# Reciprocal square roots of the query and key norms moved from VectorE to POOL, with a reordered opening

## The edit

The chain for `rn` of pairs 1 to 7 is split: VectorE clamps and scales the sums (the factor `sm` enters as exp(-2 log) before the root) and writes the seed, POOL does ten further operations, and VectorE waits for them after `divide`, `o_low` and `split_xm`. Pair 0 keeps the chain on VectorE. The statistics of the residual write their result directly, without a copy and a gate. In the opening the order of loads changes, and five matmuls without use (`dummies`) run before the first transposes and eight after instead of seven after. TensorE waits for the projection's low weights (`s_wp`) just before the projection. The first pass takes two of ScalarE's exponentials earlier.

```diff
-WARM = (10, 7)
+WARM = (10, 5, 8)
...
+            sp.dma_start(col[:, :], cols).then_inc(l_col, 16)
             load_x(0)
-            sp.dma_start(wada[:, 0, 2 * C:4 * C], wada_in[:, 0, 2 * C:4 * C]).then_inc(l_ada, 16)
...
-            act.dma_start(col[:, :], cols).then_inc(l_col, 16)
+            act.dma_start(wada[:, 0, 2 * C:4 * C], wada_in[:, 0, 2 * C:4 * C]).then_inc(l_ada, 16)
...
+            def norm_roots(at):
+
+                src, dst = n2[:, :, :], rn[:, :, :]
+                t0, t1 = (nt[:, i, :].rearrange("p (b h) -> p b h", b=2) for i in range(2))
+                pool_tt, pool_ts = nc.gpsimd.tensor_tensor, nc.gpsimd.tensor_scalar
+                n2_ready.wait(pool, at, 0)
+                pool_tt(t0, dst, dst, ALU.mult).then_inc(roots.sem, 1)
+                roots.wait(pool, at, -8)
+                pool_tt(t0, t0, src, ALU.mult).then_inc(roots.sem, 1)
+                roots.wait(pool, at, -7)
+                pool.sem_inc(pool_gate, 1)
+                pool_ts(t1, t0, RSQRT_B / RSQRT_K, RSQRT_K * RSQRT_K, ALU.add, ALU.mult).then_inc(roots.sem, 1)
+                roots.wait(pool, at, -6)
+                pool_tt(t1, t1, t0, ALU.mult).then_inc(roots.sem, 1)
...
+                pool_ts(t0, t0, -0.5, 1.5, ALU.mult, ALU.add).then_inc(roots.sem, 1)
+                roots.wait(pool, at, 0)
+                pool_tt(dst, dst, t0, ALU.mult).then_inc(rn_ready.sem, 1)
...
+                if stage < 3 and not general:
+                    norm_roots(at.ahead(1))
...
-            def stats(at, n):
+            def stats(pair, n):
...
-                link(last, gate=True)
+                link(last)
                 for b in range(2):
-                    last = nc.vector.bn_aggr(aggr[:, b, :], bn[:, b, :])
-                link(last)
-                return nc.vector.tensor_copy(stat[n][:, bass.ds(at.times(2), 2), :], aggr[:, :, :])
+                    last = nc.vector.bn_aggr(stat[n][:, 2 * pair + b, :], bn[:, b, :])
+                return last
...
                 if n < NPAIR - 1:
                     link(norm_sums(after, 1))
+                    link(scaled_norms())
+                    flat = [a[:, :, :].rearrange("p b h -> p (b h)") for a in (n2, rn)]
+                    nc.vector.tensor_scalar(flat[1].bitcast(i32), flat[0].bitcast(i32), -0.5, RSQRT_SEED, ALU.mult, ALU.add).then_inc(n2_ready.sem, 1)
...
+                if n > 0:
+                    o_low(before, 1)
+                if 0 < n < NPAIR - 2:
+                    split_xm(zero(n + 2), xm_ready, xm_hi_ready, xm_lo_ready, False)
...
                 if n < NPAIR - 1:
-                    factors = {1: (0, 8, B), NPAIR - 3: (1, 0, 4)}.get(n)
-                    norms(None, factors, s_rstd1 if n == 1 else None, between if n > 0 else None)
+                    rn_ready.wait(dve, after, 0)
                     for b in range(2):
                         qk_norm(after, b)
...
                 if 0 < stage < 3:
                     vst_ready.wait(pe, after)
+                    pe.wait_ge(s_wp, 1)
                     for b in range(2):
                         proj(before, b)
...
             pe.wait_ge(l_cst, 16)
+            dummies(WARM[1], b_s[1])
             transposes(zero(), xhat_ready, t_done)
-            dummies(WARM[1], b_s[1])
+            dummies(WARM[2], b_s[1])
...
-            pe.wait_ge(s_wp, 1)
             with pe.Fori(1, NPAIR - 3) as i:
```

More of the change, by code:

```diff
@@ L37 @@
 COND_LEAST = -80.0
+SCALE_LEAST = -30.0
 RSQRT_SEED, RSQRT_K, RSQRT_B, RSQRT_A = 1596036944.0, 0.79757808, -2.15341810, 2.08493620
@@ L122, in block_kernel @@
         one_more = sb("one_more", [P, KT])
-        sm_row = sb("sm_row", [P, H])
+        inv_sq = sb("inv_sq", [P, 2 * H])
         ok = sb("ok", [P, P + H])
@@ L127, in block_kernel @@
         bn = sb("bn", [P, 4, 6])
-        aggr = sb("aggr", [P, 2, 2])
         stat = [sb("stat1", [P, B, 2]), sb("stat2", [P, B, 2])]
@@ L187, in block_kernel @@
         s_warm, s_one_more = sem("s_warm"), sem("s_one_more")
+        s_iones = sem("s_iones")
         s_half, s_halfhi, s_halflo = sem("s_half"), sem("s_halfhi"), sem("s_halflo")
@@ L202, in block_kernel @@
         qkt_done, qk_hi_ready, qk_ready = flow("qkt_done", 2), flow("qk_hi_ready", 2), flow("qk_ready", 2)
+        n2_ready, rn_ready, roots = flow("n2_ready"), flow("rn_ready"), flow("roots", 9)
         v_done, vst_ready, vm_ready = flow("v_done"), flow("vst_ready"), flow("vm_ready", 2)
@@ L250, in _ @@
             sp.dma_start(wq_raw[:, :, 2 * C:], wqkv_in[:, :, 2 * C:]).then_inc(l_v, 16)
+            sp.dma_start(row[:, ROW_SML:], rows[ROW_SML:].partition_broadcast(P)).then_inc(l_sml, 16)
             load_x(2)
-            sp.dma_start(row[:, ROW_SML:], rows[ROW_SML:].partition_broadcast(P)).then_inc(l_sml, 16)
             sp.dma_start(mask_t[:, :], maskT).then_inc(l_mask, 16)
@@ L385, in body @@
                     o_high(before, 1)
+                if stage == 0:
+                    exps(at, 1, 0, general)
                 if stage < 3:
@@ L393, in body @@
                     v_out(after)
-                exps(at, 1, 0, general)
+                if stage > 0:
+                    exps(at, 1, 0, general)
                 values_out(at, 0)
@@ L486, in _ @@
             act.wait_ge(s_sml, 1)
-            nc.scalar.activation(sm_row[:, :], sm_row[:, :], ACT.Exp).then_inc(s_sm, 1)
+            nc.scalar.activation(inv_sq[:, 0:H], inv_sq[:, 0:H], ACT.Exp, scale=-2.0).then_inc(s_sm, 1)
             squares(zero(), 1)
@@ L509, in normalise @@
                                         ALU.mult).then_inc(xhat_ready.sem, 1)
+            def norm_roots(at):
[11 more added lines that the diff above has]
+                pool_tt(t1, t1, t0, ALU.mult).then_inc(roots.sem, 1)
+                roots.wait(pool, at, -5)
+                pool.sem_inc(pool_gate, 1)
+                pool_ts(t1, t1, RSQRT_A, None, ALU.add).then_inc(roots.sem, 1)
+                roots.wait(pool, at, -4)
+                pool_tt(dst, dst, t1, ALU.mult).then_inc(roots.sem, 1)
+                roots.wait(pool, at, -3)
+                pool_tt(t0, dst, dst, ALU.mult).then_inc(roots.sem, 1)
+                roots.wait(pool, at, -2)
+                pool_tt(t0, t0, src, ALU.mult).then_inc(roots.sem, 1)
+                roots.wait(pool, at, -1)
+                pool.sem_inc(pool_gate, 1)
+                pool_ts(t0, t0, -0.5, 1.5, ALU.mult, ALU.add).then_inc(roots.sem, 1)
+                roots.wait(pool, at, 0)
+                pool_tt(dst, dst, t0, ALU.mult).then_inc(rn_ready.sem, 1)
             def v_pad(at, b):
@@ L566, in body @@
                     maxima(at, 1)
+                    if stage < 3:
+                        norm_roots(at.ahead(1))
                 if stage < 3:
@@ L597, in _ @@
             nc.gpsimd.memset(vm[:, :, :, :], 1.0).then_inc(s_vones, 1)
+            nc.gpsimd.memset(inv_sq[:, H:2 * H], 1.0).then_inc(s_iones, 1)
             nc.gpsimd.memset(o[:, :], 0.0).then_inc(s_zero, 1)
@@ L687, in rsqrt @@
                 return step(lambda dst, src, tmp: dve_stt(dst, tmp[1], 1.5, dst, ALU.add, ALU.mult))
-            def stats(at, n):
+            def stats(pair, n):
                 for b in range(2):
-                    last = nc.vector.bn_stats(bn[:, b, :], x1[:, bass.ds(at.times(2, b), 1), :])
-                link(last, gate=True)
+                    last = nc.vector.bn_stats(bn[:, b, :], x1[:, 2 * pair + b, :])
+                link(last)
                 for b in range(2):
-                    last = nc.vector.bn_aggr(aggr[:, b, :], bn[:, b, :])
-                link(last)
-                return nc.vector.tensor_copy(stat[n][:, bass.ds(at.times(2), 2), :], aggr[:, :, :])
+                    last = nc.vector.bn_aggr(stat[n][:, 2 * pair + b, :], bn[:, b, :])
+                return last
             def stats_x(n):
@@ L746, in norm_sums, with scaled_norms @@
                 return nc.vector.tensor_reduce(n2[:, b, :], sq[:, b, :].rearrange("p (h d) -> p h d", d=D), AX.X, ALU.add)
+            def scaled_norms():
+                return nc.vector.scalar_tensor_tensor(n2[:, :, :], n2[:, :, :], 1e-24, inv_sq[:, None, :].to_broadcast([P, 2, 2 * H]),
+                                                      ALU.max, ALU.mult)
             def norms(last, beside=None, beside_ready=None, between=None):
@@ L756, in norms @@
                     tasks.append(variances(*beside)[1])
-                link(nc.vector.tensor_scalar(flat[0], flat[0], 1e-24, None, ALU.max))
+                link(scaled_norms())
                 link(rsqrt(*tasks, between=between))
-                last = nc.vector.tensor_tensor(rn[:, :, 0:H], rn[:, :, 0:H], sm_row[:, None, :].to_broadcast([P, 2, H]), ALU.mult)
-                link(last)
                 if beside_ready:
@@ L805, in body @@
                     link(norm_sums(after, 1))
+                    link(scaled_norms())
+                    flat = [a[:, :, :].rearrange("p b h -> p (b h)") for a in (n2, rn)]
```

(28 more changed lines are left out.)

## The program it belongs to

```python
ada = (silu(cond_BD) @ Wada.T + bada).reshape(Bs, 1, 6, Cx)
gamma1, gamma2, scale1, scale2, shift1, shift2 = [ada[:, :, i, :] for i in range(6)]
def attn(xin):
    q, k, v = heads(xin @ Wqkv.T + qkv_bias)
    sm = exp(minimum(scale_mul_log, log(100.0)))
    qn = q / maximum(norm(q, axis=-1, keepdims=True), 1e-12) * sm
    kn = k / maximum(norm(k, axis=-1, keepdims=True), 1e-12)
    p = softmax(einsum('bhqd,bhkd->bhqk', qn, kn) + attn_bias, axis=-1)
    return merge(einsum('bhqk,bhkd->bhqd', p, v)) @ Wproj.T + bproj
x = x + attn(_ln(x) * (scale1 + 1.0) + shift1) * gamma1
h = gelu_tanh((_ln(x) * (scale2 + 1.0) + shift2) @ Wfc1.T + bfc1)
x = x + (h @ Wfc2.T + bfc2) * gamma2
```

## The kernel as it stood

| what | value |
|---|---|
| median of 3 runs | 230.83 us (230.44 to 231.66) |
| profiled execution, its span | 231.72 us, 229.9 us |
| TensorE, VectorE, ScalarE, POOL busy | 93%, 76%, 61%, 45% |
| passes from the first product of a pass with the values to the next, from 48.00 us | 13.05, 13.01, 13.56, 14.00, 13.36 us |
| TensorE, VectorE, POOL busy in the pass of 13.01 us | 12.78, 10.20, 7.30 us |
| the same in the pass of 14.00 us | 13.00, 12.05, 7.30 us |
| granted TensorE clock from 41.8 to 48.0 us; in the passes after | 0.72; 1.00 |

### Profiler output for the unedited kernel

One profiled execution on the slowest core, in us unless ns is written; L12 is line 12 of the kernel. 1 busy time (PEld: TensorE's weight loads), 2 busy tenths in 40 slices (PEclk: granted clock), 3 DMA queues, 4 the chain that ended last, 5 costly groups with the idle time before them and its releaser, 6 DMA issues.

```text
span 229.9 us, 6151 instructions
## 1 busy us (share of the span) xinstructions
PE 213.3 (93%) x2249; PEld 194.1 (84%) x2249; DVE 174.4 (76%) x480; ACT 140.8 (61%) x329; POOL 104.0 (45%) x96
## 2 busy tenths in 40 slices
PE   6798988799999999989998989999999999999993
PEld 5685776778888988868797879999999999999992
DVE  3879599677777798899894676998655699655575
ACT  2456799488998989888988783525252525252300
POOL 3250813318275572915137531844364444353473
PEclk9799999799999999999999999999999999999999
DMA  6999065000000000000000053001010101010102
GB/s 213 309 381 380 22 187 188 0 3 0 0 1 1 0 0 0 3 0 4 0 4 0 3 225 143 0 3 47 0 46 0 46 0 46 0 46 3 47 1 94
DMA packets 6613, 14.05 MB, mean 61 GB/s; under 512 B 848, under 2 KB 2992, under 8 KB 6464
## 3 DMA queue, kind: packets, MB, share of 16 engines
q1 hardware_dynamic: 6016, 13.18, 16.1%
q10 hardware_dynamic: 576, 0.62, 0.9%
HBM read 11.67 MB, written 2.13 MB: 60 GB/s over the span
## 4 chain that ended last, share of the span: by engine, by line
PE 66%; DVE 19%; ACT 5%; issue 5%; POOL 2%; DMA 1%; DVEq 0%; ACTq 0%; POOLq 0%
PE bank L1014 48%; PE bank L1083 5%; PE bank L1068 3%; PE bank L1091 3%; PE bank L1054 3%; PE bank L1004 2%; DVE n L746 2%; DVE o_lo L791 2%; DMA col<-in_cols 1%; ACT wada L335 1%; DVE qm_lo L776 1%; PE bank L1097 1%; DVE o L785 1%; DVE bn L704 1%; ACT o_hi L349 1%
## 5 line engine op out<-in xcount | busy, mean ns | idle before, releaser
L363 ACT ACTIVATE prob<-bank,col 128x256 f32<-128x256 f32 x64 | 26.7, 472 | 44.0 <-PE bank L1014 44.0
L499 POOL TENSOR_TENSOR hid_lo<-prob,hid_hi 128x512 fp32r<-128x512 f32 x16 | 20.9, 1320 | 47.9 <-DVE hid_hi L925 47.9
L1014 PE MATMUL bank<-xm_hi,w_hi 128*128 128x256 f32 x128 | 36.7, 287 | 0.2
L1014 PE MATMUL bank<-w_hi,hid_hi 128*128 128x256 f32 x128 | 36.3, 283 | 0.0
L1014 PE MATMUL bank<-xm_hi,w_lo 128*128 128x256 f32 x128 | 35.9, 280 | 0.0
L1014 PE MATMUL bank<-xm_lo,w_hi 128*128 128x256 f32 x128 | 35.9, 280 | 0.0
L1014 PE MATMUL bank<-w_lo,hid_hi 128*128 128x256 f32 x128 | 35.7, 279 | 0.0
L1014 PE MATMUL bank<-w_hi,hid_lo 128*128 128x256 f32 x128 | 35.7, 279 | 0.0
L925 DVE CAST hid_hi<-prob 128x512 fp32r<-128x512 f32 x32 | 17.6, 568 | 12.5 <-PE bank L1014 12.2
L1014 PEld LDWEIGHTS bank<-xm_hi,w_hi 128*128 128x128 f32 x128 | 24.1, 188 | 1.0 <-issue 1.0
L300 ACT ACTIVATE xm<-bank,mod 128x128 f32<-128x128 f32 x64 | 24.3, 469 | 0.3 <-PE bank L1004 0.3
(11 more groups left out here) (139 smaller groups left out, 562.3 us busy)
## 6 DMA issues: line engine op xcount, KB each, us to landing
gam<-gammas_scratch SPq DMA_DIRECT2D x4, 512.0 KB, 5.8
gam<-gammas_scratch SPq DMA_DIRECT2D x1, 2048.0 KB, 8.2
out<-xs SPq DMA_DIRECT2D x7, 256.0 KB, 2.0
xs<-in_x SPq DMA_DIRECT2D x3, 512.0 KB, 9.7
wada<-in_wadaT SPq DMA_DIRECT2D x2, 512.0 KB, 8.1
w_raw<-in_wfc1T SPq DMA_DIRECT2D x1, 1024.0 KB, 12.6
gam<-in_wfc2T SPq DMA_DIRECT2D x1, 1024.0 KB, 14.9
xs<-in_x SPq DMA_DIRECT2D x2, 256.0 KB, 5.1
```

Of the source, the lines that this page charges most:

```text
L363: last = nc.scalar.activation(hid[:, n, :], unit_bank(at, u)[:, t * TOK:(t + 1) * TOK], ACT.Gelu_apprx_tanh, bias=col[:, COL_B1 + n:COL_B1 ...
L499: return nc.gpsimd.tensor_tensor(dst, whole, hi.bitcast(f32), ALU.subtract)
L1014: last = nc.tensor.matmul(dst, a, w, start=start and n == 0, stop=stop and n == len(steps) - 1)
```

## A guess before measuring

TensorE was taken as nearly full in attention (12.78 of 13.01 us). From 230.8 us: -1.5 statistics passes, -0.8 opening, +0.5 late qkn in five passes, +0.4 first pass, giving 229.4 us, range 226.8 to 233.5 us.

## Timing with the edit

New time over old: 1.0176, so slower.

The changed kernel takes 234.89 us (median of 4: 236.75, 233.85, 235.93, 233.84) beside 231.01 us; ratio 1.0176, 95% interval 1.0092 to 1.0259. It is slower; whether by 2% or more is open, since 2% lies inside the interval. The profiled execution took 236.75 us, the longest of the four, with a span of 234.8 us, 4.9 us more than the span of before.

A forecast was written before the change was run, and what follows sets the result against it.

The forecast's parts named there:

- the opening: Kernel's start: warmer transposes (1.08 us against 0.6 later) and one multiplication fewer per chain were to gain 0.8 us.
- the three passes that also hold the residual's statistics: Attention passes of 13.56, 14.00 and 13.36 us were to come near 13.1 us, some 1.5 us gained in all.
- the slip: First attention pass: transposes of qkn, starting at 33.00 us, were to start about 2.7 us later; net loss 0.4 us.
- another wait: First attention pass: a TensorE wait of which 0.4 us was to be swallowed by the later transposes.
- The price of a POOL step: Moved chain on POOL: at most 0.51 us per operation on 128x64, an estimate of 4.8 us for ten.
- The steady pass: Attention: qkn's first half about 0.2 us late for the next pass's transposes; 0.5 us net over five passes.
- The strongest way to the other side: POOL step 0.6 us, ten 6 us, qkn over 1 us late in six passes: 235 us; chance of slower 0.30.

## Review

### Why the prediction was wrong

Forecast were 229.4 us, range 226.8 to 233.5; measured were 234.89 us. Two steps failed outright: the opening was to gain 0.8 us and lost time, and the three passes that also hold the residual's statistics were to gain 1.5 us without a term for the layer norm's chain that had run in the gaps of the moved one.

**The main cause: the chain on POOL, above all for pair 1.** The chain is the ten small dependent operations that finish the reciprocal square root. Set beside the kernel before of the same session, the kernel with the opening's extra dummies taken out loses 1.8 us (233.49 against 231.69 us), and with the whole chain back on VectorE besides it gains 3.0 us (228.34 against 231.31 us). Moving the chain to POOL thus costs 4.8 us, the dummies cost 2.1 us, and the rest of the change gains 3.0 us: together the 3.9 us of the result. Of the 4.8 us, 3.8 are pair 1's: with the dummies taken out and its chain alone put back on VectorE the kernel takes 229.72 us, beside 233.49 us. In the first pass there is no work to hide ten POOL operations behind; TensorE waits 2.78 us for `qkn`, and in the profile the granted clock, full at first, then averages 0.51 over 3.1 us. The fall is the smaller part of the price. With the dummies taken out the clock fell behind the same wait and the first pass took 16.62 us; with the layer norm's chain moved in two later passes besides, it stayed at 1.00 in the profile, and the first pass, in which nothing else differs, took 15.71 us. With pair 1 on VectorE it takes 13.40 us.

**The first pass: the slip was seen, two sizes were not.** The prediction let the transposes of `qkn` slip by 2.7 us and set against it the 1.9 us that TensorE had waited for the projection's low weights (the change waits for them later) and 0.4 us of another wait, for a net loss of 0.4 us. The pass, from its first product with the values to that of the next, became 0.35 us longer (16.43 to 16.78 us). That the net held is luck, since both sides were larger: with the dummies taken out, pair 1's chain on POOL costs 3.2 us in this pass, and the wait that the change cancels was worth more than its 1.9 us. In the kernel before, the granted clock fell behind that wait too (columns: length, PE busy, granted clock, DMA share, GB/s):

```profile
39.90:41.80 1.90, 0.01 (x3) 1.00 0.00 0
41.80:46.10 4.30, 4.30 (x41) 0.63 0.00 0
```

Without either wait, with pair 1 on VectorE, the pass takes 13.40 us, 3 us less than before. The change bought this and paid it back on POOL. The share of the later wait by itself was not measured. The Trainium skill, "TensorE: Matmul & The Clock Gate", section "What's actually happening", calls the lower level of 1.2 GHz the default and the upper of 2.4 GHz one that activity releases; the rows agree, with a granted clock of 0.51 behind the idle stretch.

**The opening: forecast a gain of 0.8 us, and it was a loss.** The step counted on warmer transposes, which were to take less than the 1.08 us of before; in the profile they took 1.05 us, and the first pass's first product with the values starts 2.4 us later than before (33.64 against 31.21 us). TensorE had not left the lower level, and the five extra dummies, 2.48 us long, stood ahead of transposes whose data had been ready. Not all of the 2.4 us is theirs: in the kernel with the dummies as before and the whole chain on VectorE, TensorE was as late to rise in the profile (the sixteen small products ahead of the transposes took 3.43 us in both), and its first product starts at 32.08 us. So the extra dummies stand for about 1.6 us there, and about 0.9 us (32.08 against 31.21 us) came without them. In the medians they cost 1.4 us (234.89 against 233.49 us without them) and, with pair 1 on VectorE, 1.6 us (231.36 against 229.72 us); set beside before of each session it is 2.1 and 2.0 us. The Trainium skill, "TensorE: Matmul & The Clock Gate", section "What's actually happening", says that the point at which the clock rises varies from run to run, by 500 ns either way. The traces agree that it varies, but show far more: the lower level lasted to about 15 us in the changed kernel's profile, and in that of the same kernel with pair 1 on VectorE the five dummies, from 8.16 us on, already took 1.43 us instead of 2.48 us.

**The passes that also hold the residual's statistics: forecast a gain of 1.5 us over three, near 13.1 us each.** Two came true, 13.56 to 13.26 and 14.00 to 13.08 us. But POOL was hardly needed for it: with the chain on VectorE and the rest of the change they take 13.03 and 13.47 us, so the other edits bring most of it. The third went from 13.36 to 14.69 us. The step overlooked VectorE's chain for the layer norm's factors, until then interleaved with the moved chain, which now runs alone. It makes this pass, the sixth, 1.3 us longer and the second, which the sum did not treat apart, 1.8 us. That it is this chain and not the wait for POOL's shows with the dummies as before, pair 1 on VectorE and the factors put ahead of that wait: VectorE then does not wait for POOL's chain in the sixth pass, and the pass takes 15.12 us. With the whole chain on VectorE, the factors again in its gaps, the two passes take 13.38 and 13.03 us. Moving the factors ahead of the wait for POOL, with the dummies as before, took 233.13 us beside 233.49 us, so their place is not the remedy. In the sixth pass a step of the factors also runs beside a longer operation of POOL and ends with it: 0.73 us instead of 0.17 us in the changed kernel, 1.22 us instead of 0.16 us with the factors put ahead. The prediction had no term for POOL holding VectorE up; that POOL does so is read from the rows and was not tested by a run of its own.

**The price of a POOL step was about right.** Forecast were 4.8 us for the ten operations; they took 4.2 us in the first pass and 4.58 us in a steady one. The steady pass was to be 0.2 us late and took 13.06 against 13.01 us. The Trainium skill, "GPSIMD Engine Reference", section "Elementwise — side-by-side cycle accounting", gives POOL about twice VectorE's time for an addition of 2048 elements. No run here has that length; on 64 elements a two-tensor step is busy for 0.32 us against 0.23 us, 1.4 times as long. The longer chain comes as much from the steps' number and the gaps between them: ten at 0.42 to 0.46 us on average, where seven at 0.26 us stand behind the seed with pair 1 on VectorE.

**The strongest way to the other side** named 235 us, but by POOL steps of 0.6 us that make each of six passes over 1 us late. The time is near, the reason is not: steps were under 0.5 us, and three of the seven passes, the first, second and sixth, carry all of the loss that is not the opening's.

### What to carry to other kernels

Moving work to an idle engine lengthens its latency; ask in each pass, the first and those with extra work above all, what hides it, since an average pass that hides it says nothing of these. A chain of small dependent operations may also be carrying another chain in its gaps: take one away and the other costs its full time (1.3 and 1.8 us in two passes here). A wait of TensorE costs more than its length when the clock falls behind it (0.9 us more behind 2.78 us here), and matmuls meant to raise the clock belong where nothing ready has to queue behind them.

### What the runs showed of the hardware

- TensorE's clock rises at very different moments in the opening. Behind the same ten dummies the same sixteen small products took between 1.85 and 3.43 us in eight profiles, and in the changed kernel's the lower level lasted to about 15 us, though TensorE had been busy without a pause from 1.82 us. The granted clock is printed as 1.00 over that stretch (5.90 us from 9.60 us); the level is read there from the instructions: five dummies in 2.48 us, against seven in 1.84 us at the upper level.
- The clock does not fall behind every wait. Behind the same wait of 2.78 us in the first pass it was granted at 0.51 over the next 3.40 us in one profile and at 1.00 in another; behind a wait of 1.92 us in the kernel before it fell to 0.63 on average over 4.30 us.
- Two dependent chains on VectorE, alternating, take 0.34 us for a step of each (46.77 to 47.11 us with the whole chain on VectorE); alone a step of the larger one takes 0.26 us (29.77 to 30.03 us with pair 1 on VectorE), and the smaller one's next step starts 0.20 us after the one before (54.56 to 54.76 us in the changed kernel).
- A small VectorE operation beside a running POOL operation can take as long as that one has left. The scaling of the sums took 0.23 us in the first pass of the changed kernel and 0.40 to 0.56 us in five later ones, and in each of the five it ended 0.08 or 0.09 us behind POOL's `vm`. With the whole chain on VectorE it took 0.22 us. No run moved the POOL operation alone, so the cause is read from the rows.
